# Spectral application in two halves by output channel, with expert weights requested from ScalarE

## The edit

The output channels are cut into two halves (`EH` = 64), and the frequencies into 5 spans of 20 or 18 quads: 10 pairs of half and span, each with an even and an odd set, so 20 sets. A step makes 3 matrices' columns of up to 160 elements instead of 4 of 96 or 104; each set has 22 steps in five runs, each followed by two quarter-bank applications of 256 columns for each group. PSUM holds 5 banks of products and 3 of results. SBUF addresses are given by hand, so that the first half of `mat` has a place outside the distance layer's large buffers and is loaded at that layer's end; the second half is loaded in the application. The filters' spectra (`hats`) are cut and spread in the distance layer. The table `tab` no longer shares the place of `gf1`; the GpSimd copies of it are gone. The rows are stored and loaded by pair, all on SyncE; the inverse's table `idft` is loaded once the first half is done; the inverse has seven row sets, the last of 16 rows. ScalarE requests `w1b` when the last product is made, two loads of `w1a` one application later, and the other four at the start of the inverse stage.

```diff
@@ -41,16 +41,29 @@
+HALVES = 2
+EH = C // HALVES
-CHUNK_QUADS = (13, 12, 12, 12, 13, 12, 12, 12)
-CHUNKS = len(CHUNK_QUADS)
-ROW_GROUPS = (0, 1, 2, 3), (4, 5), (6,), (7,)
+CHUNK_QUADS = (16, 16, 16, 16, 17, 17)
+YB = 5
+SINGLES = (4, 5)
+ROW_SETS = CHUNKS + 1
+SPANS = (20, 20, 20, 20, 18)
+NS = len(SPANS)
+PAIRS = HALVES * NS
+DONE_AFTER = ((0,), (1,), (2,), (3, 4), (5, 6))
+W1_EARLY = 2
...
+SBUF_BASE = 16512
+AT_SPREAD, AT_IDENT, AT_MEAN, AT_GATHER, AT_X, AT_MASK, AT_SMALL = 0, 8192, 8704, 9216, 9472, 15744, 18880
+AT_R1 = 19008
+AT_R2 = AT_R1 + 32768
+AT_R3 = AT_R2 + 32768
+AT_Q = AT_R3 + 98304
+AT_PX = 212832 - 8192
...
+def load_matrices(eng, dram, mat, mat_in, h):
+    per = SLOTS // HALVES
+    for odd in range(2):
+        for s in range(SLOTS):
+            eng.dma_start(mat[s:128:SLOTS, odd].rearrange("k (q e) d -> k q (e d)", q=per),
+                          dram["mat_parts"][h * per:(h + 1) * per, :, MAT_PART[s], odd].rearrange("q k c -> k q c")).then_inc(mat_in[odd], 16)
...
                 sp.wait_ge(cut, 3 * (piece + 1))
                 sp.dma_start(dram["mat_parts"].rearrange("q k s a c -> (q k) s a c")[:, :, :, part], mpart[:])\
                   .then_inc(parts_stored, 16)
+                if piece == 0:
+                    sp.wait_ge(hats_cut, 3)
+                    sp.dma_start(dram["hat_parts"], hpart[:]).then_inc(hats_stored, 16)
+                    sp.wait_ge(hats_stored, 16)
+                    parts = dram["hat_parts"].rearrange("(g r) h f -> h r g f", r=RG)
+                    for s in range(SLOTS):
+                        sp.dma_start(hats[s:128:SLOTS].rearrange("k a (h f) -> k (a h) f", h=2), parts[HAT_PART[s], 0:K_F]).then_inc(hats_in, 16)
+            sp.wait_ge(set_free, BOX_DONE)
             sp.wait_ge(parts_stored, 16 * PIECES)
+            sp.wait_ge(hats_in, 16 * SLOTS)
+            load_matrices(sp, dram, mat, mat_in, 0)
...
+                    act.activation(hpart[:, 0], hat[:], ACT.Copy).then_inc(hats_cut, 1)
+                if n in HATS_AT[1:]:
+                    act.wait_ge(hats_left, HATS_AT.index(n))
+                    act.activation(hpart[:, HATS_AT.index(n)], hat[:], ACT.Copy).then_inc(hats_cut, 1)
+                if n - 2 in HATS_AT[:2]:
+                    dve.wait_ge(hats_cut, HATS_AT.index(n - 2) + 1)
+                    dve.tensor_tensor(hat[:], hat[:], hpart[:, HATS_AT.index(n - 2)], ALU.subtract).then_inc(hats_left, 1)
...
+def kept_table(dram, n):
+    flat = dram["utab"].rearrange("n c q u -> (n c q u)")[0:NS * C * SMAX // QUAD * UC]
+    return flat.rearrange("(n c q u) -> n c q u", n=NS, c=C, u=UC)[n, :, 0:SPANS[n]]
...
             return src[:, :, :, None].to_broadcast([128, NF // QUAD, QUAD, 2 if p == 0 else 1])
         def _(sp):
+            sp.dma_start(dft[:], dram["dft"]).then_inc(dft_in, 16)
             sp.dma_start(mu[:], dram["mu"]).then_inc(mu_in, 16)
-            sp.dma_start(dft[:], dram["dft"]).then_inc(dft_in, 16)
-            for s in range(SLOTS // 2):
-                load_matrices(sp, 0, s)
-            for s in range(SLOTS // 2):
-                load_matrices(sp, 1, s)
-                load_matrices(sp, 1, s + SLOTS // 2)
             sp.wait_ge(re_ok, 2 * B)
             sp.wait_ge(im_ok, 2 * B)
-            for n in range(2, CHUNKS):
-                sp.dma_start(dram["utab"][n, :, 0:CHUNK_QUADS[n]], chunk_table(tab, n)).then_inc(tab_out, 16)
+            for n in range(NS):
+                sp.dma_start(kept_table(dram, n), tab[:, span_start(n):span_start(n) + SPANS[n]]).then_inc(tab_out, 16)
...
-                load_matrices(act, 0, s)
-            act.activation(hpart[:, 0], hat, ACT.Copy).then_inc(hats_cut, 1)
             norm.act_squares(act)
-            act.wait_ge(hats_cut, 3)
-            act.dma_start(dram["hat_parts"], hpart[:]).then_inc(hats_stored, 16)
             for n in range(2 * B):
+            act.wait_ge(muw_ok, 1)
...
+def kept_rows(dram, h):
+    flat = dram["yt"].rearrange("n y f p e -> (n y f p e)")
+def store_rows(eng, dram, yc, i, bank, out):
+    h, n = divmod(i, NS)
+    units, singles = kept_rows(dram, h)
+    u = YB * n + 2 * bank
     for f in range(QUAD):
-        if quads == 1:
-            own = yc[RG * f + f:RG * (f + 1):QUAD, y, 0:C]
+        if bank < 2:
+            eng.dma_start(units[u:u + 2, f].rearrange("u p e -> p u e"), yc[f:128:QUAD, 2 * bank:2 * bank + 2, f]).then_inc(out, 16)
+        elif n < NS - 1:
+            eng.dma_start(units[u, f], yc[f:128:QUAD, YB - 1, f]).then_inc(out, 16)
         else:
-            own = yc[f:RG * quads:QUAD, y, f * C:(f + 1) * C]
-        eng.dma_start(dram["yt"][n, y, f, 0:YR // QUAD * quads], own).then_inc(y_out, 16)
+def stored(i):
+    return 16 * QUAD * (i + 1)
+def load_rows(eng, dram, ys, i, rows_in):
+    h, n = divmod(i, NS)
+    units, singles = kept_rows(dram, h)
+    half = slice(h * EH, (h + 1) * EH)
+    for s in DONE_AFTER[n]:
+        if s < CHUNKS:
+            rows = units[4 * s:4 * s + 4].rearrange("u f (g w r) e -> r (u f g) w e", g=GROUPS, r=2)
+        else:
+            rows = singles.rearrange("f (g w r) e -> r (f g) w e", g=len(SINGLES), r=2)
+        count = rows_used(s) // 2
+        for r in range(2):
+            eng.dma_start(ys[r * count:(r + 1) * count, s, :, half], rows[r]).then_inc(rows_in[s], 16)
+IDFT_LOADS = 3 + 2 * len(SINGLES)
...
-    EQ = 4
-    NQ = C // EQ
-    GB = 4
+    EQ = 3
+    NQ = -(-EH // EQ)
+    GB = 5
+    RUNS = (5, 5, 4, 4, 4)
+    RESULT_AT = (10, 19)
+    STRETCHES = (((0, 0), (1, 0)), ((0, 1), (1, 1)), ((2, 0), (3, 0)), ((2, 1), (3, 1)), ((4, 0), (4, 1)))
+    SETS = 2 * PAIRS
-        gf = [m.sb("gf0", [128, 2 * FMAX, C])[:], gf1]
-        uc = m.sb("uc", [128, 2, FMAX // QUAD, UC])
-        yc = m.sb("yc", [128, YB, 512])
+        gf = [m.at(f"gf{i}", [128, 2 * SMAX, EH], AT_R3 + i * 40960)[:] for i in range(2)]
+        uc = tab[:, 0:2 * SMAX // QUAD].rearrange("c (n q) u -> c n q u", n=2)
-        yp = m.psum("yp", YB)
+        yp = m.psum("yp", 3)
...
         def _(sp):
-            sp.wait_ge(tab_out, 16 * (CHUNKS - 2))
-            for n in range(CHUNKS - 1):
-                if n == CHUNKS - 2:
-                    sp.wait_ge(g_made, (SETS - 1) * NQ)
-                    gather_rows(sp, 1)
-                for y, quads in banks_of(n):
-                    sp.wait_ge(y_dve if y % 2 else y_act, copies(n, y))
-                    store_rows(sp, dram, yc, n, y, quads, y_out[y] if n < CHUNKS - 2 else late_out)
-                if n + 2 < CHUNKS:
-                    sp.wait_ge(applied, 2 * n + 2)
-                    load_table(n + 2)
-            sp.wait_ge(g_made, SETS * NQ)
-            for half, chunks in enumerate((slice(0, CHUNKS // 2), slice(CHUNKS // 2, CHUNKS))):
-                sp.dma_start(idft[:, chunks], dram["idft"][:, chunks]).then_inc(idft_in[half], 16)
-        @block.gpsimd
+            load_matrices(sp, dram, mat[1], mat_in[1], 1)
+            for dst, name in zip(gate, ("gate_w", "gate_b")):
+                sp.dma_start(dst, dram[name]).then_inc(gate_in, 16)
+            sp.wait_ge(tab_out, 16 * NS)
+            sp.dma_start(w[:], dram["w_conv"]).then_inc(w_in, 16)
+            sp.dma_start(bias[:], dram["b_conv"]).then_inc(w_in, 16)
+            for i in range(PAIRS):
+                sp.wait_ge(y_act, 2 * i + 1)
+                store_rows(sp, dram, yc, i, 0, y_out[0])
+                sp.wait_ge(y_dve, i + 1)
+                store_rows(sp, dram, yc, i, 1, y_out[1])
+                sp.wait_ge(y_act, 2 * i + 2)
+                store_rows(sp, dram, yc, i, 2, y_out[2])
+                if i + 2 < PAIRS:
+                    n = (i + 2) % NS
+                    sp.wait_ge(applied, 2 * i + 2)
+                    sp.dma_start(uc[:, i % 2, 0:SPANS[n]], kept_table(dram, n)).then_inc(uc_in[i % 2], 16)
+                if i == NS:
+                    sp.wait_ge(g_made, NS * 2 * NQ)
+                    load_inverse(sp, dram, idft, idft_in)
+                if i:
+                    for bank in range(3):
+                        sp.wait_ge(y_out[bank], stored(i - 1))
+                    load_rows(sp, dram, ys, i - 1, rows_in)
...
                 if step >= GB:
-                    pe.wait_ge(g_dve if q % 2 else g_act, (step - GB) // 2 + 1)
-                for e in range(EQ):
-                    mm = pe.matmul(gp[:, q % GB, e * 2 * nf:(e + 1) * 2 * nf], mat[:, odd, q * EQ + e],
-                                   sp_["hats"][:, odd].rearrange("p (r f) -> p r f", r=2)[:, :, f0:f0 + nf],
+                    pe.wait_ge(g_dve if (step - GB) % 2 else g_act, (step - GB) // 2 + 1)
+                for k, e in enumerate(range(q * EQ, min(q * EQ + EQ, EH))):
+                    mm = pe.matmul(gp[:, step % GB, k * 2 * nf:(k + 1) * 2 * nf], mat[h][:, odd, e],
+                                   hats[:, odd].rearrange("p (r f) -> p r f", r=2)[:, :, f0:f0 + nf],
                                    start=True, stop=True)
                 mm.then_inc(g_made, 1)
...
```

(159 more changed lines are left out.)

343 lines of the change are left out of this document (114 added, 229 removed).

## The program it belongs to

```python
# layer 0
x = x + L1_distance_conv(_ln_c(x), W)          # -sum |w - patch|, 3x3, 128 -> 128
t = _to_tokens(x)
u = _ln_t(t)
Vf = rfft(phi); Uf_p = rfft(u); Uf_m = rfft(u * sgn)
U_plus = irfft(Vf * Uf_p); U_minus = irfft(Vf * Uf_m) * sgn
out = einsum('btkd,k,kde->bte', U_plus, s, Mpp) + einsum('btkd,k,kde->bte', U_minus, s, Mpm)
t = t + out + autoregressive_part(u)           # four options, weighted by a gate
# layer 1
x = x + conv3x3(_ln_c(x)) + bias
logits = u @ gate_w.T + gate_b; probs = softmax over tokens; top 8 tokens per expert
h = gelu([pooled, 1] @ weight1[e]); y = [h, 1] @ weight2[e]   # 64 experts, 128 -> 512 -> 128
t = t + scatter_add(y * topv)
```

## The kernel as it stood

| what | us |
|---|---|
| time, median of 3 runs (1143.94 to 1146.1) | 1145.81 |
| time of the profiled execution | 1144.64 |
| span in its profile, slowest core (8 cores: 1136.6 to 1142.8) | 1142.8 |
| PE busy / DVE / ACT | 1087.1 / 902.1 / 866.2 |
| distance layer's last matmul ends | 741.5 |
| application: first product starts, last application ends | 797.65, 1005.1 |
| experts' first matmul starts | 1093.99 |
| last expert weights land (end of the chain's last DMA wait) | 1131.96 |
| DMA share and GB/s, 1020 to 1040 | 0.73, 246 |
| 1040 to 1060 | 0.99, 344 |
| 1060 to 1080 | 0.99, 340 |
| 1080 to 1100 | 0.89, 316 |
| 1100 to 1120 | 1.00, 330 |

### One profiled run, no edit

The page is one execution under the profiler, slowest core; times in us unless marked ns, Lnnn a source line. Parts: engine busy times, 40 slices in busy tenths (PEclk is TensorE's granted clock), DMA queues, the critical chain, the costliest instruction groups (busy, mean ns, idle before and its releaser), DMA issues. The chain is left out here.

```text
span 1142.8 us, 28572 instructions; the slowest of 8 cores (1136.6 to 1142.8 us)
## 1 busy us (share of the span) xinstructions
PE 1087.1 (95%) x12897; PEld 593.7 (52%) x12897; DVE 902.1 (79%) x1113; ACT 866.2 (76%) x837; POOL 17.6 (2%) x124
## 2 busy tenths in 40 slices
PE   6999999999999999999999999959999999989896
PEld 4554556554554553545654545535655555545542
DVE  6999999899999999999999999734766666603311
ACT  5999999999999999999999999813656655500210
POOL 1000000000000000000000000000000000200010
PEclk8999999999999999999999999989999999989998
DMA  6000004000003100002200000099111101269996
GB/s 172 2 23 23 2 1 103 2 1 2 2 2 69 35 1 2 2 2 48 56 2 1 2 2 29 2 252 270 41 31 32 36 27 50 52 141 343 342 320 207
DMA packets 27139, 78.04 MB, mean 68 GB/s; under 512 B 4094, under 2 KB 13248, under 8 KB 24920
## 3 DMA queue, kind: packets, MB, share of 16 engines
q1 hardware_dynamic: 24922, 72.21, 21.7%
q10 hardware_dynamic: 1648, 3.20, 1.1%
q0 software_dynamic: 448, 0.80, 0.3%
HBM read 66.75 MB, written 9.44 MB: 67 GB/s over the span
## 5 line engine op out<-in xcount | busy, mean ns | idle before, releaser
L647 PE MATMUL a_acc<-a_diff,a_selectors 128*32 128x378 f32 (+3 forms) x8704 | 697.9, 480 | 15.3 <-ACT a_diff L421 9.5
L421 ACT ACTIVATE a_diff<-s_fp,a_neg 128x1512 f32<-128x1512 f32 (+2 forms) x388 | 550.9, 2458 | 6.4 <-PE a_acc L647 6.3
L647 PEld LDWEIGHTS a_acc<-a_diff,a_selectors 128*32 128x32 f32 x8704 | 371.8, 110 | 339.3 <-issue 206.6
L556 DVE TENSOR_SCALAR a_diff<-a_z,a_w 128x1458 f32<-128x1458 f32 (+2 forms) x532 | 493.8, 994 | 9.9 <-PE a_acc L647 9.0
L421 ACT ACTIVATE a_diff<-a_z,a_neg 128x1512 f32<-128x1512 f32 (+2 forms) x104 | 150.7, 1545 | 6.0 <-DVE a_z L266 4.2
L959 PEld LDWEIGHTS bm_gp<-h_hats,k_mat 128*128 128x128 bf16 x2048 | 92.6, 97 | 77.1 <-ACT h_gf L1052 37.5
L568 DVE SCALAR_TENSOR_TENSOR a_diff<-a_z,a_w,a_diff 128x1512 f32<-128x1512 f32 x64 | 114.5, 1789 | 0.7
L959 PE MATMUL bm_gp<-h_hats,k_mat 128*128 128x96 bf16 (+1 forms) x2048 | 112.2, 206 | 1.6 <-PEq L665 1.5
L1052 ACT ACTIVATE bm_gf<-bm_gp 128x384 f32<-128x384 f32 (+1 forms) x128 | 58.1, 496 | 46.7 <-PE bm_gp L959 46.5
L1020 DVE COPY h_gf<-bm_gp 128x384 f32<-128x384 f32 (+1 forms) x128 | 66.5, 561 | 32.8 <-PE bm_gp L959 32.6
L1020 DVE COPY bm_gf<-bm_gp 128x384 f32<-128x384 f32 (+1 forms) x128 | 66.8, 561 | 29.2 <-PE bm_gp L959 29.1
(11 more groups left out here) (227 smaller groups left out, 437.6 us busy)
## 6 DMA issues: line engine op xcount, KB each, us to landing
k_w1a<-in_w SPq DMA_DIRECT2D x10, 2048.0 KB, 21.2
a_cand<-in_mat SPq DMA_DIRECT2D x4, 2048.0 KB, 17.3
k_mat<-in_w SPq DMA_DIRECT2D x4, 2048.0 KB, 46.3
k_mat<-scratch_mat_parts SPq DMA_DIRECT2D x12, 512.0 KB, 30.4
scratch_mat_parts<-a_mpart SPq DMA_DIRECT2D x4, 768.0 KB, 7.3
scratch_utab<-h_gf SPq DMA_DIRECT2D x5, 576.0 KB, 10.4
bm_uc<-scratch_utab SPq DMA_DIRECT2D x5, 576.0 KB, 4.3
k_mat<-in_idft SPq DMA_DIRECT2D x2, 1274.0 KB
```

The lines of the kernel that those rows point to most:

```text
L421: act.activation(placed(n, g, t), image(t, source), ACT.Relu, bias=neg[:, t.j, t.tap, g:g + 1]).then_inc(act_tile, 1)
L556: dve.tensor_scalar(placed(n, g, t), image(t), scalar, None, ALU.max).then_inc(dve_tile, 1)
L647: mm = pe.matmul(to, selectors[:, t.j * PER_GROUP:(t.j + 1) * PER_GROUP], at, start=(n == 0), stop=(n == STEPS - 1), skip_group_check=True)
```

## Forecast, written ahead of the run

Bounds: a chain of stages paced by TensorE up to the experts, then the weights' stream. Terms: 6.7 + 3 + 0 + 3.5 - 1 = 12 us off, about 1133.5 us, range 1124 to 1143.

## On the chip

Run time went up by 2.7%.

The changed kernel took 1180.57 us at the median (1173.95 to 1295.94), the kernel before 1144.88 us: a ratio of 1.0272, with a 95% interval of 1.0247 to 1.0297 (it leaves out the disturbed executions, which the median has in it). The profiled execution took 1173.95 us; its slowest core spans 1172.2 us, the fastest 1155.8. The forecast was 1133.5 us and faster.

The account below looks back on a forecast made before the run.

Parts of the forecast that it names:

- The forward stage, forecast 6.7 us less: Forward transform: its 6.7 us wait for the table, with matrices' transfers beside it, goes because these come earlier.
- The distance layer, forecast 1 us more: Distance layer, whose engines are full: cutting the spectra there costs about 1 us.
- The application, forecast 3 us less: Application: 20 sets at some 10.2 us, about 204 us, against 207.5 for 16 sets; 3 us off.
- The inverse, forecast no change: Inverse stage: table wait and four products saved, set against late rows requested amid 2 MB weight transfers; taken to cancel.
- a table wait of 4.6 us: Inverse stage: the 4.6 us wait for its table goes.
- the strongest way to the other side: Row transfers crawl between weights, holding the inverse 12 us; narrower applications cost 20 sets by 0.5 us; then about 1150.
- the 10 us named beside it for narrower applications: Application, in the slower case: narrower applications pay their start each time, 20 sets by 0.5 us.
- the 2.6 us for four products fewer: Inverse stage: 28 products replace 32, at 0.65 us each, 2.6 us less.
- The experts, forecast 3.5 us less: Expert weights: requested 25 us earlier, no remainder to queue behind; last landing some 3.5 us nearer the experts' start.

## Review

### Why the prediction was wrong: 16 MB of weights were sent ahead of rows that TensorE waits for

The main cause is the request of the experts' first weights from ScalarE before the last rows of the spectral result had been fetched. These rows go through DRAM in pieces of 256 bytes. Among 16 MB of weights a 64 KB load of rows took (median) 17.0 us from request to landing, without them 3.3; SyncE's 8 requests for rows took 21.0 us instead of 5.9, and held the stage's barrier. The inverse transform, the stage that needs these rows, ended 62 to 65 us after the last application instead of 27 to 30. With the weights requested after the rows, and all else of the change in place, it ended 33 to 36 us after it, and the kernel took 1137.8 us, 0.9% less than before, where the changed one took 2.7% more.

- **The forward stage, forecast 6.7 us less**, the whole wait for the transform's table. Near in size, in part by luck. The application starts 5.8 us earlier on core 0 and 5.9 on core 7, but the wait for the table only fell from 5.4 to 1.4 us there and from 5.1 to 3.6. Another 2.7 us on core 7 came ahead of the table, where TensorE starts to turn the tokens 9.6 us into the stage instead of 12.3; in the kernel before, ScalarE made four requests for matrices (4.0 us) and a copy of the spectra ahead of its squares there, and these are gone from the stage.
- **The distance layer, forecast 1 us more** for cutting the spectra there. It cost nothing that shows: its last matmul ends at 741.4 in both on the slowest cores.
- **The application, forecast 3 us less.** Right in direction, under-sized: 207.4 us became 197.9 on core 0 and 198.9 on core 7. I had reckoned 10.2 us for a set; the trace shows 9.96, and the first set's products take 7 us (790.5 to 797.7) where they took 9.3 (797.65 to 806.95). The forecast also took off 3 us where its own figures, 204 us against 207.5, give 3.5.
- **The inverse, forecast no change.** This is the step that failed. I set a table wait of 4.6 us and four products fewer (2.6 us) against rows that are requested "in the midst of 2 MB weight transfers", and let them cancel, with no price for a small transfer beside large ones. The danger was named as the strongest way to the other side, but at 12 us. (With the 10 us named beside it for narrower applications, which did not come, that way adds up to some 1155 us and not to the 1150 that it gives.) It came to 36.6 us on core 0. By the medians of the cores, 28.4 us from the last application to the inverse's end became 63.1; with the weights late it is 35.1, so 28 us go away, and about as much goes away when the weights are early but the last two pairs' rows are not fetched at all (31 to 36 us). Part of it is a second price of the same wait: TensorE comes back with a granted clock of 0.50, at which its last 16 matmuls took 12.9 us; with the weights late they took about 8.2 at 0.81 (core 7).
- **What remains of the rows' own form.** With late weights the inverse still ends some 7 us later after the application than before. Some 5 of them are its start, 9.5 to 9.8 us after the last application instead of 3.6 to 5.4. SyncE, which holds the barrier, makes 20 requests in 13.5 us around that time. With 8 of the 20 left out, and the weights early, the start came 7.2 to 8.8 us after it, so the requests have a part in it; how much of the rest is theirs no run shows. The other 1 to 2 us are the matmuls: 56 take 23.1 to 25.7 us, where 64 took 23.0 to 24.5, so the 2.6 us for four products fewer did not come. On core 7 the last 16 run at 0.81, and half of these use only 16 rows.
- **The experts, forecast 3.5 us less** from a drained queue. About the size where nothing waited for the last rows: from the first expert matmul to the core's end 45.7 us (median of the cores), 49.0 before. In the changed kernel itself it was less, 48.3 us over all cores and 47.3 on the six with the full clock. With only 4 MB early it was 46.2 and with all weights late 48.5, so that the drained queue is the reason is argued, not shown.
- **The lower clock on some cores, not forecast.** In both profiles of the changed kernel, two or four cores hold a granted clock of about 0.8 through the convolution and to the end, which costs the slowest core some 11 us (118.5 and 118.8 us from the inverse's end to the core's own on cores 6 and 7, 105.6 to 110.6 on the others). No core showed it in the convolution with the inverse undelayed, neither before nor in the three kernels with late, partly late or early weights whose inverse ended within 38 us of the application. With the wait made artificially, by 18 small fetches one after another and the DMA engines 6% busy, four cores showed it again, so it needs no weight traffic beside the wait. But the wait for the last rows does not start it: on core 7 of the changed kernel 0.81 begins at 1020 and that wait at 1027, with the artificial wait it begins 6 to 11 us ahead. And the level itself needs no such wait: in the three kernels with the undelayed inverse every core has 0.81 for 6 to 15 us in or right behind the inverse, and is back at 1.00 by the convolution. And in three of seven executions of the kernel before, of which no profile was taken, two or four cores had a mean clock of 0.961 to 0.966 against 0.980 to 0.988 on the others, and took some 12 us longer. What the profiles show with the delay alone is that some cores keep it for the 100 us that follow. What starts it, what holds it and which cores it takes stay open.

The balance: on a core with the full clock -5.8 - 9.5 + 36.6 - 4.1 = +17.2 us. On core 7 it is -5.9 - 8.5 + 35.6 + 11.1 = +32.3 us, the span of the slowest core; its last term has the lower clock in it, with about 11.

The Trainium skill has a rule that bears on the main step: by "DMA: Bandwidth & Descriptors", section "Queues, rings and completion order", SyncE's and ScalarE's queues run on the same 16 DMA engines, and each engine takes turns between the queues it has work for, packet by packet. The trace agrees in kind: a second queue did not shield the rows. By the list of queues of core 7 from 988 to 1045, the 1120 packets of ScalarE's queue carried 16.25 MB, 14.5 KB each, and the 2480 of SyncE's carried 0.56 MB, 0.23 KB each. By that rule a turn for a row piece would be paid with a much larger turn for weights; no run here changed the size of the weights' packets, or told a wait for the engines from one for the memory, so this is argued.

### What to carry to other kernels

Before a large load is moved earlier, list every small transfer that will then be in flight on the critical path, price one of them beside full DMA engines (here 3.3 us became 17.0, and the issuing engine was held as well), and request the large load only behind the last small one (1137.8 us here with all of it behind, 1141.5 with a quarter of it ahead and the rest after the rows had landed). Ask also what the early load can buy: here the later loads had to wait for the experts' own products, and a head start of 20 to 35 us was worth some 3 us at the end. A wait of TensorE costs more than its length: after 12 to 15 us of waiting its matmuls came back at half the clock (0.50).

### What the hardware showed that I had not expected

- A request for a transfer took SyncE about 0.7 us with the DMA engines lightly loaded (8 in 5.9 us) and up to 6.6 us with them full (8 in 21.0 us, core 7): the load reaches back to the issuing engine, and from there to the stage's barrier.
- A granted clock of 0.81, between the 0.50 and the 1.00 that the kernel before shows from 985 on. With the weights late every core had it for 8 to 15 us in or right behind the inverse (core 7: 1015 to 1029); with the inverse delayed two cores in one profile and four in two others had it from the inverse on and, with short dips, to the end. Cores of the same die stood at 1.00 meanwhile. In the same kernels all eight cores hold 1.00 in the application (960 to 980), where TensorE is as busy.
